# First group of a fused attention and feed-forward kernel: order of the rests, two queues for the keys, four score buffers

**Profiler page.** The page is one execution under the profiler, slowest core; times in us unless marked ns, Lnnn a source line. Parts: engine busy times, 40 slices in busy tenths (PEclk is TensorE's granted clock), DMA queues, the critical chain, the costliest instruction groups (busy, mean ns, idle before and its releaser), DMA issues.

```text
span 401.6 us, 6453 instructions
## 1 busy us (share of the span) xinstructions
PE 369.7 (92%) x2224; PEld 327.0 (81%) x2224; DVE 287.6 (72%) x499; ACT 151.6 (38%) x276; POOL 170.2 (42%) x144
## 2 busy tenths in 40 slices
PE   4896769999999999999999999999999999969896
PEld 3696569897999789888989789888989799867695
DVE  2779665799559975698569965897569954995443
ACT  4463552244342552245243353245134433242300
POOL 7448994078015921196016901394107601530000
PEclk9896989999999999999999999999999999999999
DMA  8706103200440034101430033102420044001301
GB/s 278 270 12 225 53 1 119 65 2 27 130 135 0 0 104 123 60 0 58 129 100 0 28 104 105 52 0 87 129 71 0 26 123 140 1 2 50 106 2 52
DMA packets 22638, 29.82 MB, mean 74 GB/s; under 512 B 2400, under 2 KB 12768, under 8 KB 22624
## 3 DMA queue, kind: packets, MB, share of 16 engines
q1 hardware_dynamic: 22064, 28.31, 22.8%
q10 hardware_dynamic: 560, 1.32, 0.9%
HBM read 19.13 MB, written 8.39 MB: 69 GB/s over the span
## 4 chain that ended last, share of the span: by engine, by line
PE 56%; DVE 28%; issue 5%; ACT 4%; DMA 3%; POOL 2%; DVEq 0%; SPq 0%
PE rows L343 7%; PE rows L345 7%; PE rows L344 7%; PE feat L343 6%; PE feat L345 6%; PE feat L344 6%; DVE soft L1052 4%; PE aux L343 4%; DVE ssum L1062 3%; PE aux L345 3%; PE aux L344 3%; DVE smx L1057 3%; PE feat L395 2%; DVE o_h L1042 2%; PE score L343 2%
## 5 line engine op out<-in xcount | busy, mean ns | idle before, releaser
L850 POOL TENSOR_TENSOR soft<-soft,smx 128x512 f32<-128x512 f32 x32 | 34.1, 1067 | 85.4 <-DVE smx L1057 84.5
L837 POOL TENSOR_TENSOR vdiag<-tmp,keep 128x1024 fp32r<-128x1024 f32 x8 | 15.7, 1968 | 83.8 <-DVE tmp L1026 83.8
L635 ACT ACTIVATE soft<-soft 128x512 f32<-128x512 f32 x32 | 20.1, 629 | 49.0 <-POOL soft L850 49.0
L861 POOL TENSOR_TENSOR soft<-soft,srec 128x512 f32<-128x512 f32 x32 | 36.3, 1135 | 1.8 <-DVE srec L1064 1.8
L343 PE MATMUL feat<-c_y,wd 128*128 128x256 f32 x128 | 36.9, 288 | 0.0
L344 PE MATMUL feat<-c_y,wq 128*128 128x256 f32 x128 | 36.2, 283 | 0.0
L344 PE MATMUL feat<-c_y,wd 128*128 128x256 f32 x128 | 36.2, 283 | 0.0
L343 PE MATMUL feat<-c_y,wq 128*128 128x256 f32 x128 | 36.2, 283 | 0.0
L345 PE MATMUL feat<-c_y,wq 128*128 128x256 f32 x128 | 36.2, 283 | 0.0
L345 PE MATMUL feat<-c_y,wd 128*128 128x256 f32 x128 | 36.2, 283 | 0.0
L599 ACT ACTIVATE probsT<-soft 128x512 fp32r<-128x512 f32 x32 | 20.1, 628 | 29.7 <-DVE soft L1075 29.7
(11 more groups left out here) (192 smaller groups left out, 1141.7 us busy)
## 6 DMA issues: line engine op xcount, KB each, us to landing
xin<-swap SPq DMA_DIRECT2D x16, 256.0 KB, 2.8
xin<-in_x SPq DMA_DIRECT2D x7, 512.0 KB, 3.3
x<-in_x SPq DMA_DIRECT2D x14, 256.0 KB, 2.6
swap<-x SPq DMA_DIRECT2D x14, 256.0 KB, 2.4
out<-x SPq DMA_DIRECT2D x14, 256.0 KB, 2.1
kdiag<-soft SPq DMA_DIRECT2D x64, 32.0 KB, 2.0
wq_raw<-in_wq SPq DMA_DIRECT2D x2, 512.0 KB, 8.3
wo_raw<-in_wo SPq DMA_DIRECT2D x2, 512.0 KB, 9.8
```

Source lines behind the costliest of these rows:

```text
L635: act.activation(soft[:, p % 3, :], soft[:, p % 3, :], ACT.Exp).then_inc(s_exp, 1)
L837: pool.tensor_tensor(vdiag[:, :, :, 0].rearrange("p s b c d -> p (s b) c d"), vnat.rearrange("p (n e) -> p n e", e=2 * HD)[:, :, HD:2 * HD ...
L850: pool.tensor_tensor(s, s, smx[:, p, :].unsqueeze(2).to_broadcast((P, 2 * HC, SEQ)), ALU.subtract).then_inc(s_sub, 1)
L861: pool.tensor_tensor(s, s, srec[:, p, :].unsqueeze(2).to_broadcast((P, 2 * HC, SEQ)), ALU.mult).then_inc(s_norm, 1)
```

**Timings so far.**

- time, median of 3: 403.09 us
- profiled execution: 403.36 us, span 401.6 us
- mean granted clock of TensorE: 0.983 of full
- busy: TensorE / its weight load: 369.7 us (92%) / 327.0 us
- busy: VectorE, GpSimd, ScalarE: 287.6, 170.2, 151.6 us

**Reference program.**

```python
# cond: mixes the 32 rows of each batch with a matrix of its own
att = softmax(MLP(cond_128))                       # (64, 8)
c1 = einsum('boi,bih->boh', att @ weight, x) + (att @ bias_k)[:, :, None]
# attention: 32 heads of 16, one key and one value head for all, ALiBi, causal
q = c1 @ Wq; k, v = split(c1 @ Wkv)
x = x + softmax(q k^T / 4 + alibi) v @ Wo
# grouped convolution of 9 taps + context, then base weight and 8 low-rank experts
y = conv(x, weight) + (cond_128 @ c_weight.T)[:, :, None] + fside[None, :, None]
coeffs = softmax(mean(y) @ Wq.T @ keys.T / sqrt(128))
x = x + y @ W_org.T + sum_e coeffs[e] * (y @ down[e]) @ up[e]
```

**Modification.**

`soft` gets a sixth buffer, so each pair of scores has its own, and the two transposed ones move to 4 and 5. In group 0 VectorE makes the rests of x, GpSimd waits until the mixing matrix is made and all of `wq` has its rests, and the order of the weight splits on ScalarE, VectorE and GpSimd is another. The scale of the keys is put into the key weights, so every group's key split reads PSUM directly. Four of the eight key transfers of group 0 are issued by ScalarE. The warming products are fewer or elsewhere. In the groups of the loop, two VectorE instructions of the expert half change places with two of the softmax.

```diff
-        soft = sb("soft", [P, 5, DIM])
+        soft = sb("soft", [P, 6, DIM])
...
         @block.sync
-            for h in range(HC):
+            for h in range(0, HC, 2):
                 spread_k(0, h)
...
         @block.tensor
-            warm(6)
+            warm(3)
...
             def mix(g):
                 pe.wait_ge(x_hi, g + 1)
-                pe.wait_ge(x_lo, NQ * (g + 1))
                 pe.wait_ge(mix_ready, g + 1)
                 for q in range(NQ):
+                    if first or q == 0:
+                        pe.wait_ge(x_lo, q + 1 if first else NQ * (g + 1))
...
             def c1_transpose(g):
                     mm.then_inc(c1_tr, 1)
+                    if isinstance(g, int) and g == 0:
+                        warm(1 + q)
...
             mix(0)
-            warm(2)
             c1_transpose(0)
-            warm(4)
             kv(0)
...
         @block.scalar
+            def spread_first_k(h):
+                src = 32 * (h % 4)
+                act.dma_start(kdiag[HD * h:HD * (h + 1), :, h, :].bitcast(F32),
+                              kv_hl[src:src + HD, :, :].bitcast(F32)).then_inc(k_spread, 16)
             def kv_split(g):
-                act.wait_ge(kv_t, g + 1)
-                copy(kv_hl[:, HI, :], kvt).then_inc(kv_hi, 1)
+                act.wait_ge(kv_mm, g + 1)
+                copy(kv_hl[:, HI, :], small[:, 0:GT]).then_inc(kv_hi, 1)
...
             def front_and_back(g, weights=False):
                 c1_split(g)
+                if weights:
+                    for c in range(PH):
+                        split_weight("worg", c)
                 kv_split(g)
+                if weights:
+                    for c in range(PH):
+                        split_weight("wu", c)
...
+            act.activation(kv_in[:, :, 0:HD], kv_in[:, :, 0:HD], ACT.Copy, scale=HD ** -0.5).then_inc(kv_scaled, 1)
...
             c1_split(0)
+            x_split(1)
             split_weight("wo", 0)
             split_weight("wo", 1)
-            x_split(1)
             kv_split(0)
+            for h in range(1, HC, 2):
+                spread_first_k(h)
+            q_split(0, 0)
             split_weight("wo", 2)
             split_weight("wo", 3)
-            q_split(0, 0)
+            q_split(0, 1)
             split_weight("wd", 0)
             split_weight("wd", 1)
+            exp(0, 0)
             split_weight("wd", 2)
-            q_split(0, 1)
+            exp(0, 1)
             split_weight("wd", 3)
...
         @block.gpsimd
-            x_split(0, 0)
-            x_split(0, 1)
             pool.wait_ge(kvc_hi, 1)
+            pool.wait_ge(mix_ready, 1)
...
+            pool.wait_ge(mixs_dve, 10)
             pool.wait_ge(mix_prod, 1)
+            pool.wait_ge(w_lo["wq"], PH)
             mix_product(1, staging[:, 0, :])
             x_split(1, 0)
             x_split(1, 1)
             v_spread(0)
             mix_diag(1)
-            split_weight("wd", 0)
-            split_weight("wd", 1)
-            split_weight("wd", 2)
+            split_weight("wo", 2)
+            split_weight("wo", 3)
...
-            probs_rest(0, 0)
...
-            probs_rest(0, 1)
...
             def front_and_back(g, weights=False):
                 mix_product(g + 1, staging[:, 0, :])
                 if weights:
-                    split_weight("wd", 3)
-                    for c in range(PH):
-                        split_weight("worg", c)
-                    for c in range(PH - 1):
-                        split_weight("wu", c)
+                    pool.wait_ge(p_lo23, 2 * g)
+                    for name in ("wd", "worg"):
+                        for c in range(PH):
+                            split_weight(name, c)
                 v_spread(g)
                 if weights:
-                    split_weight("wu", PH - 1)
+                    for c in range(PH):
+                        split_weight("wu", c)
...
         @block.vector
+            x_rest(0)
             dve.wait_ge(mlp_mm, 4)
-            dve.tensor_copy(mix_att[:], small[:, 0:NB4 * MIX].rearrange("p (q k) -> p q k", k=MIX))\
-               .then_inc(mixs_dve, 1)
...
-                    mix_att[:, q:q + 1, :].to_broadcast((P, SEQ, MIX)),
+                    att[:, q:q + 1, :].to_broadcast((P, SEQ, MIX)),
...
+            x_rest(1)
+            dve.tensor_copy(mix_att[:], att).then_inc(mixs_dve, 1)
...
-            split_weight("wq", 0)
-            split_weight("wq", 1)
+            for c in range(PH):
+                split_weight("wq", c)
...
             def kv(g):
-                dve.wait_ge(kv_mm, g + 1)
-                dve.tensor_scalar(kvt, small[:, 0:GT], kp("kvscale"), None, mult).then_inc(kv_t, 1)
...
             def s_shifted(g, p, first):
-                if p == 3:
-                    dve.wait_ge(s_tr, n - 2)
-                elif not first:
+                if not first:
                     dve.wait_ge(s_tr, PAIRS * g)
-                s = soft[:, p % 3, :]
+                s = soft[:, p, :]
...
             c1_rest(0)
-            split_weight("wq", 2)
-            split_weight("wq", 3)
             kv(0)
             mix_reduce(1, staging[:, 0, :])
+            q_rest(0, 0)
             split_weight("wo", 0)
             split_weight("wo", 1)
-            q_rest(0, 0)
-            split_weight("wo", 2)
             q_rest(0, 1)
-            split_weight("wo", 3)
...
+            probs_rest(0, 0)
             s_total(0, 3)
+            probs_rest(0, 1)
...
             def front_and_back(g):
                 coef_3(b)
+                hidden(b, 0)
                 s_total(g, 2)
-                hidden(b, 0)
+                h_rest(b, 0)
                 s_shifted(g, 3, False)
-                h_rest(b, 0)
                 hidden(b, 1)
```

More of the change, by code:

```diff
@@ L114, in build @@
         keep_bank = sb("keep_bank", [P, SEQ * MIX])
-        start = soft[:, 3:5, :].rearrange("p a b -> p (a b)")
+        start = soft[:, 4:6, :].rearrange("p a b -> p (a b)")
         def st(name):
@@ L172, in build @@
         expert_prod = kp("wq2")[:, 0:PH * GB * EXPERTS]
-        kvt = tmp[:, 0, 0:GT]
-        kv_hl = soft[:, 3, :].bitcast(F32R).rearrange("p (s n) -> p s n", s=2)
+        kv_hl = soft[:, 4, :].bitcast(F32R).rearrange("p (s n) -> p s n", s=2)
         vnat = tmp[:, 1, :]
@@ L209, in build @@
         c1_mm, c1_t, c1_tr, c1_hi, c1_lo = sem("c1_mm"), sem("c1_t"), sem("c1_tr"), sem("c1_hi"), sem("c1_lo")
-        kv_mm, kv_t, kv_hi, kv_lo, v_tr, v_ready = (sem("kv_mm"), sem("kv_t"), sem("kv_hi"), sem("kv_lo"),
+        kv_mm, kv_scaled, kv_hi, kv_lo, v_tr, v_ready = (sem("kv_mm"), sem("kv_scaled"), sem("kv_hi"), sem("kv_lo"),
                                                     sem("v_tr"), sem("v_ready"))
@@ L374, in agg @@
             def agg():
-                pe.wait_ge(mixs_dve, 10)
+                pe.wait_ge(mixs_dve, 9)
                 pe.matmul(sc[1][:, 0:NB4], st("bank_bias"), attd[:], start=True, stop=True).then_inc(agg_mm, 1)
             def mix(g):
+                first = isinstance(g, int) and g == 0
                 pe.wait_ge(x_hi, g + 1)
-                pe.wait_ge(x_lo, NQ * (g + 1))
                 pe.wait_ge(mix_ready, g + 1)
                 for q in range(NQ):
+                    if first or q == 0:
+                        pe.wait_ge(x_lo, q + 1 if first else NQ * (g + 1))
                     ms = [mixd[:, s, q].rearrange("p a b -> p (a b)") for s in (HI, LO)]
@@ L387, in mix @@
                     split_mm(feat[q], ms[HI], ms[LO], xs[HI], xs[LO], True, True).then_inc(c1_mm, 1)
-                    if isinstance(g, int) and g == 0 and q == 0:
+                    if first and q == 0:
                         agg()
@@ L634, in exp @@
                 act.wait_ge(s_sub, PAIRS * g + p + 1)
-                act.activation(soft[:, p % 3, :], soft[:, p % 3, :], ACT.Exp).then_inc(s_exp, 1)
+                act.activation(soft[:, p, :], soft[:, p, :], ACT.Exp).then_inc(s_exp, 1)
             def probs_split(g, p):
@@ L639, in probs_split @@
                 copy(probsT[:, HI, 2 * p:2 * p + 2].rearrange("p a b c -> p (a b c)"),
-                     soft[:, 3 + p % 2, :]).then_inc(p_hi, 1)
+                     soft[:, 4 + p % 2, :]).then_inc(p_hi, 1)
             def o_split(b, q):
@@ L677, in h_split, with front_and_back @@
                      tmp[:, k, :]).then_inc(h_hi, 1)
-            def front_and_back(g):
+            def front_and_back(g, weights=False):
                 b = g - 1
@@ L739, in _ @@
             act.wait_ge(kvc_in, 16)
+            act.activation(kv_in[:, :, 0:HD], kv_in[:, :, 0:HD], ACT.Copy, scale=HD ** -0.5).then_inc(kv_scaled, 1)
+            act.wait_ge(kv_scaled, 1)
             copy(wkv[:, HI], kv_in.unsqueeze(2).to_broadcast((P, PH, 4, 2 * HD)))
@@ L747, in _ @@
             c1_split(0)
+            x_split(1)
             split_weight("wo", 0)
             split_weight("wo", 1)
-            x_split(1)
             kv_split(0)
+            act.wait_ge(zeroed, 3)
```

(75 more changed lines are left out.)

**After the run.** Run time went down by 1.3%.

The kernel after takes 397.9 us (median of 4 runs, 396.81 to 399.12) beside 402.8 us (402.12 to 403.76) of the kernel before. The ratio on record is 0.9868, with a 95% interval of 0.9843 to 0.9894; the two medians alone give 0.9879. Times and ratios leave out two executions that were far slower than the others of the same kernel, one of 461.85 us of the kernel before and one of 2000.85 us in an experiment. The profiled execution of the kernel after took 398.03 us, with a span of 396.2 us, 5.4 us less than before.

A forecast was written before the change was run, and what follows sets the result against it. Bound by the chain to group 0's second attention product: matrix about 3, keys and queries 2, softmax 2, summed as 7 us; less 0.5 to 1 at the convolution, plus 0.3 from all groups: 396.6 us, range 393.8 to 400.2.

The forecast's parts named there:

- the forecast summed up 7 us: Second attention product of group 0: the gains of mixing matrix, keys and queries, and softmax together bring it 7 us earlier.
- a quiet GpSimd: Mixing matrix of group 0: with GpSimd quiet and the attention-weight copy off the path, it comes about 3 us earlier.
- 2 us more from keys and queries: Group 0, before the scores: moved weight rests, no key scaling and split spreads take another 2 us; scores begin near 29.
- Softmax: 2 us: Group 0 softmax: a buffer per pair, so no shift waits for a transpose, and GpSimd quiet in last rests: 2 us.
- Give-back at the convolution: 0.5 to 1 us: First convolution: weight rests running later on GpSimd slow VectorE around it, giving back 0.5 to 1 us.
- Loop: 0.3 us: Later groups: the 0.9 us wait for the hidden rest stays nearly whole; 0.3 us won from all groups.
- The rival: Group 0: fewer warming products leave queries at the lower clock, late weight rests hold up the convolution: 405 us; slower: 0.05.

**Why the prediction was right, and where its sum was wrong.**

**Direction and size.** Forecast: 396.6 us, 6.5 us less than 403.1. Measured: 397.9 us against 402.8, 4.9 us less. The range of 393.8 to 400.2 held it. At the second attention product of group 0, where the forecast summed up 7 us, the trace has 4.78 (53.29 to 48.51).

**Main cause: VectorE no longer waits for GpSimd while it makes the first mixing matrix.** The matrix was ready 2.81 us after the matmul that makes the attention weights, against 6.37 us before: 3.56 us, where about 3 were forecast. With this part alone put back, the matrix came after 5.08 us and the kernel took 400.64 us: 2.7 of the 4.9 us. In its trace 1.9 us stand up to the first convolution's context and 0.7 behind the loop, where three runs with the matrix in time lost 0.5 to 1.3 us at a lower clock as well, so 1.9 to 2.7 us are the matrix's. The named reason, a quiet GpSimd, is only half of it: with GpSimd at work right over the product but the product reading the attention weights from PSUM, the product took 0.76 us and the matrix 2.83; with GpSimd quiet and the product reading both inputs from SBUF it took 0.76 and 3.13; with GpSimd at work and both inputs in SBUF it took 1.83 and 5.08. Either remedy is enough; the change applied both. The Trainium skill says, in "SBUF — State Buffer", section "Who interferes with whom", that a VectorE instruction with two SBUF inputs contends with a GpSimd instruction that reads SBUF, and that one with at most one SBUF input, outside the two-port modes that some copies, casts and tensor_scalar operations use, does not. These products agree, and the cast, which took 1.28 us beside GpSimd before and 0.20 us in the kernel after, agrees with contention in such a mode; no run shows which mode it used.

**Where the sum failed: 2 us more from keys and queries, with scores near 29.** The stage from the first key matmul to the first score product got 0.28 us longer (11.67 to 11.95), and scores began at 31.19. Two terms were left out. First, a transfer costs the engine that issues it: ScalarE's four key transfers take 3.74 us and stand ahead of its first query split, which started 6.42 us after the first key matmul; with all eight transfers on SyncE it started after 4.58 us. The Trainium skill says, in "Trainium Kernel Development and Optimization", section "Key Constraints", that issuing from several engines concurrently saves only the sequencer's issue time. Here SyncE needed 3.74 us for its four, against 5.51 for eight before, and ScalarE paid 3.74 on the path. Second, the two weight rests that were kept ahead of the second query rest met GpSimd's other two and took 3.36 us, against 2.06 for two of them before. With all four of them on GpSimd the stage took 9.33 us, 2.34 less than before, about the gain that was forecast. The two terms don't add up: in two traces in which ScalarE issued its four transfers in 2.64 and 2.65 us, with VectorE's two weight rests where they are in the kernel after, the stage took 9.93 and 9.95 us, and in one of them the second attention product came at 46.17, where the forecast (46.3) had it. So part of the miss is the long issue of one transfer on ScalarE, which came in some of the profiled executions and not in others.

**Softmax: 2 us.** Measured 1.73 (19.05 to 17.32 us). With the order of before, the fourth pair held behind the first transpose and GpSimd's weight rests not held back, it was 18.50 us. The mechanism was right, but GpSimd wasn't quiet at the end: its 1.96 us product for the next group (from 45.85) ran beside the last two probability rests, which took 1.80 us where two alone would take about 1.4 (an estimate from rests of 0.69 us).

**Give-back at the convolution: 0.5 to 1 us.** Mis-sized: the stage inside the convolution lost 2.00 us (4.66 to 6.66), since the late weight rests on GpSimd stretch VectorE's rest of the second half to 1.76 us. With those rests left out the stage took 4.58 us. The stage ahead of it, from the second attention product to the convolution, won 1.90 us that the sum didn't have. 0.49 us is a wait of the convolution for its input that went; the rest is TensorE's clock, as TensorE was busy with the same products all the rest of the stage. The stage goes with its mean granted clock in all eight traces: 15.16 to 15.37 us in three at 1.00, 16.27 to 16.37 in three at 0.91 to 0.92, 17.27 (with that wait) at 0.90 before, and 17.45 at 0.86 with the softmax as before. Those two came after TensorE had stood still for 3.93 and 3.94 us, the kernel after waited 0.47. As the clock differed between traces with the same order in this stage, it is partly luck that the two stages nearly cancel.

**Loop: 0.3 us.** Measured 0.71. The wait of 0.91 us per group for the hidden rest did go, but one of 0.6 us for the last probability rest took its place, so the period fell by 0.12 us (44.19 to 44.07). With the order of VectorE put back, the period was 44.19 and the old wait was there again. That the wait would mostly be moved was right; to which engine step was not: it went to the softmax, not to the second hidden rest.

**The rival: a lower clock for want of warming products, 405 us.** It didn't come in the trace: over 16 to 20 us, ahead of the keys, the granted clock was 1.00 after and 0.54 to 0.61 before, and over 22.5 to 28.5 us, in the queries, 1.00 in both. With the rests of `wu` left out, an edit that acts later, it did fall to 0.53 over 18 to 20 us, and the stage from the matrix to the first key matmul took 8.82 us instead of 6.71. Its other half, weight rests that hold up the convolution, cost the 2.00 us above.

**Open.** The first input landed 0.62 us later in the trace after (4.18 against 3.56), and at 3.9 to 4.2 in all six experiments; nothing in the change was tied to it. How much of the 4.9 us each later part is worth can't be read from the totals, whose intervals are 0.4 to 1.3% wide. With the softmax of group 0 and the single queue put back together the kernel took 399.77 us, with an interval of its ratio above that of after, but how the 1.9 us divide between the two and the clock is open.

**What to carry to other kernels.**

When VectorE and GpSimd work side by side, look in the timeline for small VectorE instructions that take several times their usual duration, and either move GpSimd's work or let VectorE read one input from PSUM; one of the two was enough here. Price a transfer also on the engine that issues it, when that engine's next instruction is on the path: 2.64 to 3.84 us for four here. Ask of each stage what clock TensorE had in it, before its gain is put down to the change. Read a change that moves many things stage by stage: here seven stages behind the start moved by 0.3 to 3.6 us, two of them the wrong way, and the total alone would have shown none of it.

**What was not expected of the hardware.**

Of the transfers that spread the keys in group 0, the fourth issue is often long. With two queues SyncE's fourth took 1.10 to 1.67 us in all six traces, and ScalarE's 1.45 to 1.81 us in four of them but 0.61 in the other two; the other issues took 0.59 to 0.77. In the kernel after both were long (1.71 us on ScalarE, 1.36 on SyncE) and each queue needed 3.74 us; in the run with GpSimd busy and the product reading PSUM ScalarE issued all four in 2.64 us and SyncE needed 4.05. It doesn't take two queues: with all eight on SyncE the fourth took 1.66 us as well, while in the kernel before none of the eight took over 0.74. What makes it long is open.

Where ScalarE's was long, the stage from the first key matmul to the first score product took 11.95, 12.06 and 11.70 us, and where it was short, 9.93 and 9.95, with the same instructions in that stage: ScalarE's first query split then comes sooner, and the two weight rests on VectorE took 2.5 us instead of 3.4. One execution of each kernel was profiled, so that executions of one and the same kernel differ by 2 us here is likely but not shown.

Timeline of the run with GpSimd busy:

```profile
21.50 2.64 ACTq L627 DMA_DIRECT2D kdiag<-soft  x4
...
21.49 4.05 SPq L256 DMA_DIRECT2D kdiag<-soft  x4
```
